# Placing the small pieces of a fused four-block kernel anew in its timetable

## The chip, the cores and the metric

The kernel runs on one core of one Trainium2 chip. The metric is the time on the device in microseconds (us), as the median of several runs. A core has five engines with a queue of instructions each: TensorE (PE in the profile; its weight loads are PEld), VectorE (DVE), ScalarE (ACT), GpSimd (POOL) and SyncE (SP), which here only issues transfers. Each engine takes its instructions in the order in which they were written; semaphores tie the engines together.

## The reference

For 16 batches of 256 tokens with 128 channels, four blocks follow one another, each with a residual and a tanh gate:

```python
x = x + tanh(g_xattn[0]) * L0_xattn(layernorm(x), ctx)   # causal self attention + attention over 1601 context rows, 16 heads of 8
x = x + tanh(g_ffn[0]) * L0_ffn(layernorm(x))            # rmsnorm, int8 activations, ternary weights, relu squared, 128->512->128
x = x + tanh(g_xattn[1]) * L1_xattn(layernorm(x), ctx)   # attention over the same 1601 context rows
x = x + tanh(g_ffn[1]) * L1_ffn(layernorm(x))            # 8 experts of 256, top 2 of the router's softmax weigh them
# inside L1_ffn
h = silu(x @ gate_w[e] + gate_b[e]) * (x @ up_w[e] + up_b[e])
y = sum_e probs[:, e] * (h @ down_w[e] + down_b[e])
```

## The kernel before

The work is cut into **slots**. A slot holds one tile of attention of one group of four heads (a job): the scores of 128 keys against 256 queries on TensorE (L1359, into a bank ST), the exponentials on ScalarE (L946), and on TensorE the products of the slot before with the values (L1380, into PV). Layer 0 has 60 slots (four groups with 13 context tiles and 2 self tiles each) and is called phase 0, layer 1 has 52 (four groups of 13) and is phase 1. Turn i runs phase 0 of batch i and then phase 1 of batch i-1, so the kernel has a period of 112 slots; phase.slot names a place, as 1.26 for slot 26 of phase 1.

Beside a slot stand other pieces:
- **maximum steps** (L1327 and L1339 on TensorE into a bank MX, L1073 and L1077 on VectorE): the row maxima that a later job's exponentials need. `maximum_steps` spreads them by the load that the other pieces put on VectorE. When a job has its maxima, GpSimd splits them (L801), the piece nT turns them (L1434), SyncE writes them out (max_rows<-nT, L679) and, two slots later, reads them into the queries' tile (QX<-max_rows, L689). The job's first score waits for that.
- **small pieces** by name, placed by the table BESIDE (L94): the context turned, its keys and values (ctxT, key, val, for layer 0 or 1), the layer norms (ln, a and b), the queries (xT, qc, q, k0, v0), the projections (yT, proj), the quantised feed forward (quant, a1T, hid, sq, ssq, a2T, ffn), the router (router, route1 to route3, prT), and the experts (gate, up, down 0 to 7, downb). Y is the division of a job's output by its sum (L1102 and L1104), with a product on TensorE ahead of it. In the kernel before, a loop puts each Y into slot 1 of the job behind it, and another loop puts the experts' pieces in the fixed cycle gate, up, down.
- **sends** of SyncE, placed by SEND_AT: keys0 and keys1 write the split keys of a layer to DRAM (key_rows<-kpart, L633, 2 x 1601 KB); keys0.0 to keys0.3 read one group's keys back in all products (KX<-key_rows, L646), after a wait for the write; q and Q do the same for queries (L656, L670). SyncE holds its whole queue while it waits for one of them.

Each engine walks through the same TIMETABLE, slot by slot. On TensorE a slot is: score, first maximum step, values of the slot before, the small pieces, further maximum steps. The banks that ScalarE empties form a ring of three, those that VectorE empties a ring of two, each filled in the order of the timetable. ScalarE's part of gate e (bias, L992, and tanh, L996) writes tiles that up e-1 reads on VectorE (L1186, L1191), so it waits for that; down e waits for up e on VectorE. The first turns and the last have places of their own (`moved_places`), and the experts of the last batch run at the end with no attention beside them.

## Time and profile before

| | us |
|---|---|
| median of 3 runs | 3579.85 (3568.36 to 3580.88) |
| profiled execution, its own time | 3577.46 |
| its span | 3575.7 |
| TensorE busy | 3186.3 (89%) |
| VectorE busy | 2783.2 (78%) |
| ScalarE busy | 2543.4 (71%) |
| GpSimd busy | 492.3 (14%) |

The shares are those of the whole span. They hide that the span has a start, 14 periods that are alike, and an end without attention. A row of the timeline gives the start and the length in us, the engine, the line, the operation with what it writes and reads, how many are merged, and in brackets the idle time ahead of it with what ended it.

### The profile page before, as it was taken

The page shows a single profiled execution, that of the slowest core. Times are in us where ns is not written, and L with a number is a line of the kernel's source. Part 1 is how long each engine was busy: PE and PEld are TensorE (multiplying, and loading weights), DVE is VectorE, ACT ScalarE, POOL GpSimd, SP SyncE. Part 2 cuts the span into 40 slices and gives each one's busy share as a digit, 9 for nine tenths or more (in the row PEclk, how much of TensorE's full clock was granted, in tenths as well). Part 3 has the DMA queues.
Part 4 walks back from the last instruction along what each step waited for, and adds up shares of the span by engine and source line. Part 5 has one row for each costly group of instructions (what it writes and reads, how often), then busy time and mean ns, then how long its engine had stood idle before and what let it go on. Part 6 is the DMA issues. An engine that isn't in the chain of part 4 may idle for free.

```text
span 3575.7 us, 113629 instructions
## 1 busy us (share of the span) xinstructions
PE 3186.3 (89%) x46796; PEld 1742.7 (49%) x46796; DVE 2783.2 (78%) x4687; ACT 2543.4 (71%) x5345; POOL 492.3 (14%) x980
## 2 busy tenths in 40 slices
PE   3878999999999899999989999998998999999886
PEld 1444454544545455554545555454454545455443
DVE  4757888888888788888878788887887888888673
ACT  1666777777777777777777777777767777776672
POOL 2111111111011111111111111111111111110100
PEclk8899999999999999999999999999999999999997
DMA  5313424222242322323332242423223233232200
GB/s 160 101 39 93 118 79 117 86 88 69 78 116 85 108 88 57 106 78 107 94 108 76 52 120 71 117 86 102 55 83 111 85 108 94 69 82 78 83 12 4
DMA packets 126580, 309.55 MB, mean 87 GB/s; under 512 B 18116, under 2 KB 76152, under 8 KB 126072
## 3 DMA queue, kind: packets, MB, share of 16 engines
q1 hardware_dynamic: 126072, 302.29, 29.6%
q8 instruction: 379, 6.21, 0.7%
q14 instruction: 129, 1.06, 0.1%
HBM read 160.08 MB, written 142.15 MB: 85 GB/s over the span
## 4 chain that ended last, share of the span: by engine, by line
PE 56%; ACT 16%; DVE 13%; DMA 7%; issue 6%; SPq 1%; POOL 1%; ACTq 0%; POOLq 0%; DVEq 0%
PE PV L1380 16%; PE ST L1359 14%; ACT probs L946 9%; PE MX L1327 9%; DVE mx L1073 9%; PE ST L1308 8%; PE MX L1308 6%; DMA key_rows<-kpart 4%; ACT wide_a L992 2%; DMA QX<-max_rows 2%; DVE wide_b L1191 1%; PE MX L1339 1%; ACT ctxT L900 1%; PE MX L1333 1%; ACT kpart L906 1%
## 5 line engine op out<-in xcount | busy, mean ns | idle before, releaser
L946 ACT ACTIVATE probs<-ST 128x512 f32<-128x512 f32 (+2 forms) x3584 | 1916.0, 587 | 693.8 <-PE ST L1359 685.7
L1073 DVE TENSOR_REDUCE mx<-MX 128x2 f32<-128x804 f32 x2048 | 1965.4, 992 | 442.4 <-PE MX L1327 426.5
L1380 PE MATMUL PV<-probs,VX 128*9 128x256 f32 x13312 | 1050.3, 387 | 1.2 <-ACT probs L946 0.6
L1359 PE MATMUL ST<-QX,KX 64*128 64x256 f32 (+1 forms) x6656 | 797.9, 315 | 200.9 <-ACT probs L946 117.6
L1327 PE MATMUL MX<-KX,QX 62*128 62x402 f32 x4096 | 843.8, 401 | 68.1 <-DVE mx L1073 31.0
L1359 PEld LDWEIGHTS ST<-QX,KX 64*128 64x128 f32 (+1 forms) x6656 | 543.5, 184 | 556.7 <-ACT probs L946 436.0
L1327 PEld LDWEIGHTS MX<-KX,QX 62*128 62x128 f32 x4096 | 406.3, 187 | 373.6 <-DVE mx L1073 209.6
L1380 PEld LDWEIGHTS PV<-probs,VX 128*9 128x9 f32 x13312 | 198.0, 88 | 315.2 <-issue 229.3
L801 POOL CAST npart<-nm 128x8 fp32r<-128x8 f32 x192 | 50.1, 261 | 1213.4 <-DVE nm L1088 858.2
L814 POOL TENSOR_SCALAR_AFFINE_SELECT probs<-probs 128x512 f32<-128x512 f32 x128 | 81.4, 636 | 723.8 <-ACT probs L946 722.0
L992 ACT ACTIVATE wide_a<-ST,bias_gu 128x256 f32<-128x256 f32 x256 | 107.3, 471 | 102.9 <-PE ST L1308 102.9
L782 POOL TENSOR_TENSOR kpart<-kpart 128x512 f32<-128x512 f32 (+1 forms) x128 | 133.2, 1041 | 333.5 <-ACT kpart L907 333.4
L1308 PE MATMUL MX<-down,wide_b 128*32 128x128 f32 x4096 | 145.3, 283 | 23.1 <-DVE wide_b L1191 22.7
L1077 DVE TENSOR_REDUCE mx<-MX 128x4 f32<-128x512 f32 x128 | 88.3, 690 | 74.4 <-PE MX L1339 73.9
L1308 PE MATMUL ST<-xnT,gate 128*32 128x256 f32 x2048 | 143.8, 393 | 1.4 <-issue 1.4
L1308 PEld LDWEIGHTS MX<-down,wide_b 128*32 128x32 f32 x4096 | 114.5, 113 | 62.1 <-DVE wide_b L1191 46.3
L1308 PE MATMUL MX<-xnT,up 128*32 128x256 f32 x2048 | 135.9, 382 | 1.7
L1191 DVE SCALAR_TENSOR_TENSOR wide_b<-MX,bias_gu,wide_a 128x256 f32<-128x256 f32 x256 | 112.1, 480 | 23.5 <-PE MX L1308 18.7
L1205 DVE SCALAR_TENSOR_TENSOR acc<-MX,wts,acc 128x128 f32<-128x128 f32 x224 | 68.2, 346 | 66.9 <-PE MX L1308 66.9
L1186 DVE SCALAR_TENSOR_TENSOR wide_a<-wide_a 128x512 f32<-128x512 f32 x128 | 88.1, 688 | 41.3 <-ACT wide_a L996 41.3
L1308 PE MATMUL ST<-wcv,ctxT 65*32 65x128 f32 (+1 forms) x3264 | 117.7, 273 | 0.5
L1308 PE MATMUL ST<-ctxT,wck 65*32 65x512 f32 (+1 forms) x1024 | 112.2, 511 | 1.8 <-ACT ctxT L900 1.7
(181 smaller groups left out, 2632.9 us busy)
## 6 DMA issues: line engine op xcount, KB each, us to landing
key_rows<-kpart SPq DMA_DIRECT2D x64, 1601.0 KB, 8.4
KX<-key_rows SPq DMA_DIRECT2D x256, 400.2 KB, 5.4
query_rows<-qpart SPq DMA_DIRECT2D x128, 256.0 KB, 2.7
QX<-query_rows SPq DMA_DIRECT2D x64, 256.0 KB, 4.1
ctx<-in_ctx SPq DMA_DIRECT2D x32, 384.0 KB
QS<-query_rows SPq DMA_DIRECT2D x32, 256.0 KB, 5.3
KS<-query_rows SPq DMA_DIRECT2D x32, 256.0 KB, 6.8
max_rows<-nT SPq DMA_DIRECT2D x384, 4.0 KB
```

The costliest lines, as they stand in the source:

```text
L782: g.tensor_tensor(kpart[1][:, s], kpart[1][:, s], kpart[0][:, s], ALU.subtract).then_inc(kparts_ready, 1)
L814: g.affine_select(out=v, in_=v, pattern=[[0, HQ], [1, P]], compare_op=ALU.is_ge, fill=0.0, base=0, channel_multiplier=-1).then_inc(masked, 1)
L946: a.activation(probs[0:rows, slot % P_RING, half * cols:(half + 1) * cols], act_bank(t, unit)[0:rows, 0:cols], ACT.Exp).then_inc(act_free, 1)
L992: last = a.activation(gb[:, f, :], act_bank(t, name)[:, f * T:(f + 1) * T], ACT.Identity, bias=bias_gu[:, n:n + 1])
L1073: v.reduce_max(mx[:, k, first:first + QT * 4 + 1:QT * 4], banks[:, :, 0:MXW[n % 4]], AX_X).then_inc(dve_free, 1)
L1077: v.reduce_max(out, banks[:, :, 0:PARTS * P].rearrange("p b (r n) -> p b r n", r=PARTS), AX_X).then_inc(dve_free, 1)
L1186: link(v.scalar_tensor_tensor(out=tg, in0=tg, scalar=1.0, in1=gb, op0=ALU.add, op1=ALU.mult))
L1191: s = v.scalar_tensor_tensor(out=hh[:, f, :], in0=dve_bank(t, name)[:, f * T:(f + 1) * T], scalar=bias_gu[:, n:n + 1], in1=tg[:, f, :], op ...
L1308: last = t_.matmul(out[at:end, :], lhsT[:, at:end], rhs, start=start, stop=stop)
L1327: last = t_.matmul(banks[:, j * CHUNK:j * CHUNK + keys], max_operand(side, h, slice(q * P, (q + 1) * P)), max_operand(KX, h, slice(at, at ...
L1359: last = t_.matmul(banks[half][0:n, pair * (T - lo):(pair + 1) * (T - lo)], score_operand(keys, h, slice(tile * P, tile * P + n)), score_o ...
L1380: last = t_.matmul(PV[32 * j:32 * j + D + 1, lo:T], vals[0:n, tile, h, :], probs[0:n, k % P_RING, at * (T - lo):(at + 1) * (T - lo)], star ...
```

## The change

Only the two tables change. Each small piece has a slot written out now, the Y pieces and the experts among them, and the loops that placed those are gone. Some sends move by a few slots. In the diff the lines of the table are cut to those that hold the experts, the outputs, the values chunks and the pieces around slot 19 of phase 1.

```diff
@@ BESIDE, phase 0 @@
-    0: ["ctxT1.0", "ln2a"], 1: ["Y1.3"], 2: ["ctxT1.1", "ln2b"], 3: ["yT1"], 4: ["proj1"], 5: ["ln3a"], 6: ["xb1"],
-    8: ["xT1", "ln3b"], 10: ["qc1"], 11: ["xT2"], 12: ["router"], 13: ["val1.0"], 15: ["key1.0"],
-    16: ["route1"], 17: ["val1.1"], 18: ["key1.1"], 19: ["val1.2", "route2"], 20: ["val1.3"], 21: ["key1.2"],
+    0: ["ctxT1.0", "ln2a", "Y1.3"], 1: ["ln2b"], 2: ["yT1"], 3: ["ctxT1.1"], 4: ["proj1"], 5: ["ln3a"], 6: ["xb1"],
+    8: ["xT1", "ln3b"], 10: ["xT2"], 12: ["qc1"], 13: ["val1.0", "router"], 14: ["route1"], 15: ["key1.0", "Y0.0"],
+    16: ["Y0.1", "val1.2"], 19: ["route2", "val1.1"], 20: ["route3", "key1.1"], 21: ["val1.3"], 22: ["key1.2"],
+    24: ["key1.3"], 28: ["gate0"], 29: ["up0"], 30: ["gate1"], 31: ["prT", "down0", "Y0.2"], 33: ["up1", "gate2"],
+    34: ["down1"], 35: ["Y0.3"], 39: ["up2"], 41: ["gate3"], 42: ["down2", "up3"], 43: ["gate4", "down3"],
+    44: ["Y0.4"], 45: ["up4"], 47: ["down4", "Y0.5"], 49: ["gate5"], 50: ["up5"], 51: ["gate6"], 52: ["down5"],
+    54: ["up6"], 56: ["gate7", "down6"], 57: ["up7"], 58: ["down7"], 59: ["downb", "Y0.6"]}, {
@@ BESIDE, phase 1 @@
-    13: ["quant0"], 14: ["k0"], 15: ["quant1"], 16: ["v0"], 17: ["key0.3"], 18: ["a1T"], 19: ["hid.0"], 21: ["hid.1"],
-    22: ["val0.0", "sq"], 23: ["val0.1"], 24: ["val0.2"], 25: ["val0.3", "ssq"], 26: ["rms1"], 28: ["quant2"], 29: ["quant3"], 30: ["quant4"],
+    0: ["ctxT0.0", "ln0a", "Y0.7"], 2: ["ln0b"], 3: ["yT0", "ctxT0.1"], 4: ["xb0"], 5: ["proj0", "key0.0"],
+    14: ["Y1.0", "k0"], 15: ["quant1"], 16: ["a1T"], 19: ["hid.0", "key0.3", "val0.0", "v0"], 21: ["hid.1"],
+    22: ["sq"], 23: ["val0.1"], 25: ["val0.3", "ssq", "val0.2"], 26: ["rms1"], 27: ["Y1.1"], 28: ["quant2"],
+    29: ["quant3", "quant4"], 31: ["quant5"], 33: ["quant6"], 35: ["a2T.0"], 38: ["a2T.1"], 42: ["ffn"], 47: ["Y1.2"]}]
-for n, slot in enumerate((27, 28, 30, 32, 33, 34, 35, 36, 38, 40, 41, 42, 43, 45, 47, 48, 49, 50, 51, 53, 55, 56, 57, 58)):
-    BESIDE[0].setdefault(slot, []).append(f"{('gate', 'up', 'down')[n % 3]}{n // 3}")
 for _layer in range(2):
     for _job in JOBS[_layer]:
-        if _job.number:
-            BESIDE[_layer].setdefault(_job.tile0 + 1, []).insert(0, f"Y{_layer}.{_job.number - 1}")
@@ SEND_AT, phase 1 @@
-    5: ["ctx1"], 11: ["q0"], 13: ["Q0", "q1"], 15: ["q2"], 17: ["keys0"], 19: ["keys0.0"], 20: ["Q1"], 23: ["Q2"],
-    28: ["keys0.1"], 40: ["keys0.2"]}]
+    5: ["ctx1"], 9: ["q0"], 11: ["q1"], 15: ["q2"], 19: ["keys0"], 20: ["Q0"], 21: ["keys0.0"], 24: ["Q1"],
+    25: ["Q2"], 28: ["keys0.1"], 40: ["keys0.2"]}]
```

What this does to the order is shown at three places. The first is SyncE's queue in phase 1 from the queries (query_rows) on to slot 28, in the kernel before:

```order
L656 DMA query_rows<-qpart 128x512 x2
L670 DMA QX0<-query_rows 32x8x256 x2
L656 DMA query_rows<-qpart 128x512 x2
L656 DMA query_rows<-qpart 128x2x256 x2
L633 DMA key_rows<-kpart0 128x2x1601
L633 DMA key_rows<-kpart1 128x2x1601
L679 DMA max_rows<-nT 8x128 x2
L646 DMA KX<-key_rows 32x2x1601 x2
L689 DMA QX1<-max_rows 2x2x256 x2
L670 DMA QS<-query_rows 32x8x256 x2
L670 DMA KS<-query_rows 32x8x256 x2
```

and now:

```order
L655 DMA query_rows<-qpart 128x512 x4
L655 DMA query_rows<-qpart 128x2x256 x2
L678 DMA max_rows<-nT 8x128 x2
L632 DMA key_rows<-kpart0 128x2x1601
L632 DMA key_rows<-kpart1 128x2x1601
L688 DMA QX1<-max_rows 2x2x256 x2
L669 DMA QX0<-query_rows 32x8x256 x2
L645 DMA KX<-key_rows 32x2x1601 x2
L669 DMA QS<-query_rows 32x8x256 x2
L669 DMA KS<-query_rows 32x8x256 x2
```

max_rows<-nT moved ahead of the key rows, QX1<-max_rows ahead of KX<-key_rows, and QX0<-query_rows from ahead of the key rows to behind them.

The second is TensorE in the same place, slots 17 to 19 of phase 1 (ctxT,wck 32x65 is key0.3, npart is nT1.2, ident_b,a is a1T, t1T,a1T is hid.0), before:

```order
L1308 MATMUL ST<-ctxT,wck 32x65 x4
L1359 MATMUL ST<-QX,KX 128x256 x4
L1327 MATMUL MX<-KX,QX 128x402 x2
L1380 MATMUL PV<-probs,VX 9x256 x4
L1434 MATMUL ST<-ident,npart 8x128 x2
L1308 MATMUL ST<-ident_b,a 32x128 x8
L1327 MATMUL MX<-KX,QX 128x402 x2
L1359 MATMUL ST<-QX,KX 128x256 x4
L1327 MATMUL MX<-KX,QX 128x402 x2
L1380 MATMUL PV<-probs,VX 9x256 x4
L1308 MATMUL MX<-t1T,a1T 32x512 x4
```

and now, slots 18 and 19 (wcv,ctxT is val0.0, wv,xnT is v0):

```order
L1433 MATMUL ST<-ident,npart 8x128 x2
L1326 MATMUL MX<-KX,QX 128x402 x2
L1358 MATMUL ST<-QX,KX 128x256 x4
L1379 MATMUL PV<-probs,VX 9x256 x4
L1307 MATMUL MX<-t1T,a1T 32x512 x4
L1307 MATMUL ST<-ctxT,wck 32x65 x4
L1307 MATMUL ST<-wcv,ctxT 32x128 x16
L1307 MATMUL MX<-wv,xnT 32x128 x8
L1358 MATMUL ST<-QX,KX 128x256 x4
```

key0.3 moved from two scores ahead of hid.0 to right behind it, and val0.0 and v0 follow it in the same slot.

The third is TensorE at the end, where the last batch's experts run alone (ident,wts is prT), before:

```order
L1308 MATMUL MX<-rwT,xnT 32x8 x8
L1497 MATMUL ST<-ident,wts 8x128 x2
L1308 MATMUL ST<-xnT,gate 32x256 x8
L1308 MATMUL MX<-xnT,up 32x256 x8
L1308 MATMUL MX<-down,wide_b 32x128 x16
L1308 MATMUL ST<-xnT,gate 32x256 x8
L1308 MATMUL MX<-xnT,up 32x256 x8
L1308 MATMUL MX<-down,wide_b 32x128 x16
```

and now:

```order
L1307 MATMUL MX<-rwT,xnT 32x8 x8
L1307 MATMUL ST<-xnT,gate 32x256 x8
L1307 MATMUL MX<-xnT,up 32x256 x8
L1307 MATMUL ST<-xnT,gate 32x256 x8
L1496 MATMUL ST<-ident,wts 8x128 x2
L1307 MATMUL MX<-down,wide_b 32x128 x16
L1307 MATMUL MX<-xnT,up 32x256 x8
L1307 MATMUL ST<-xnT,gate 32x256 x8
L1307 MATMUL MX<-down,wide_b 32x128 x16
```

The first two gates and the first up stand ahead of the routing weights now, and each further gate ahead of the down of the expert before it, but for gate5, which stays behind down4.

## Rows read from the trace of the kernel before

**Rows 1.** The head of the page.
```profile
span 3575.7 us, 113629 instructions
```

**Rows 2.** Stages (14 periods, tail): length, busy PE, PEld, DVE, ACT, POOL; granted clock.
```profile
334.00:3302.00 2968.00, 2738.81 (x40945) 1501.62 (x40946) 2418.65 (x4091) 2216.72 (x4662) 419.70 (x826) 0.99 0.32 90
3502.00:3576.00 74.00, 41.21 (x580) 27.28 (x580) 23.84 (x72) 13.43 (x29) 0.90 (x2) 0.68 0.01 3
```

**Rows 3.** The same view of two periods, A and B.
```profile
1183.60:1396.50 212.90, 196.35 (x2926) 107.62 (x2924) 172.70 (x292) 158.35 (x333) 29.90 (x59) 0.98 0.31 89
1396.50:1605.90 209.40, 193.88 (x2926) 106.51 (x2924) 172.63 (x293) 158.27 (x333) 30.43 (x59) 1.00 0.32 91
```

**Rows 4.** Timeline of TensorE around score 1.26, in A and in B.
```profile
1235.31 0.80 PE L1359 MATMUL ST<-QX,KX 64*128 64x256 f32 x4 [2.75 <-DMA QX<-max_rows]
...
1446.84 0.51 PE L1359 MATMUL ST<-QX,KX 64*128 64x256 f32 x4 [1.35 <-DMA QX<-max_rows]
...
1452.17 0.50 PE L1359 MATMUL ST<-QX,KX 64*128 64x256 f32 x4 [0.25 <-ACT probs L946]
```

**Rows 5.** Timeline of SyncE's issues around the same place, in A and in B.
```profile
1217.96 0.87 SPq L633 DMA_DIRECT2D key_rows<-kpart  x2
1219.07 2.70 SPq L679 DMA_DIRECT2D max_rows<-nT  x2
1229.13 0.79 SPq L646 DMA_DIRECT2D KX<-key_rows  x2
1229.97 1.23 SPq L689 DMA_DIRECT2D QX<-max_rows  x2
...
1430.91 0.87 SPq L633 DMA_DIRECT2D key_rows<-kpart  x2
...
1440.86 0.79 SPq L646 DMA_DIRECT2D KX<-key_rows  x2
```

**Rows 6.** Transfers: KB each, median us from issue to landing.
```profile
KX<-key_rows SPq DMA_DIRECT2D x256, 400.2 KB, 5.4
...
QX<-query_rows SPq DMA_DIRECT2D x64, 256.0 KB, 4.1
...
out_x<-acc SPq DMA_DIRECT2D x16, 128.0 KB, 2.4
```

**Rows 7.** Timeline of TensorE in A: v0, scores 1.18 and 1.20.
```profile
1214.88 0.62 PE L1308 MATMUL MX<-wv,xnT 128*32 128x128 f32 x16
...
1217.26 0.50 PE L1359 MATMUL ST<-QX,KX 64*128 64x256 f32 x4 [0.19 <-ACT probs L946]
...
1220.61 0.50 PE L1359 MATMUL ST<-QX,KX 64*128 64x256 f32 x4
```

**Rows 8.** Timeline of TensorE: waits behind ctxT0.0, ctxT1.0 and nT1.0.
```profile
1399.68 0.50 PE L1359 MATMUL ST<-QX,KX 64*128 64x256 f32 x4 [0.57 <-ACT probs L946]
...
1489.36 0.50 PE L1359 MATMUL ST<-QX,KX 64*128 64x256 f32 x4 [0.78 <-ACT probs L946]
...
1590.03 0.50 PE L1359 MATMUL ST<-QX,KX 64*128 64x256 f32 x4 [0.76 <-ACT nT L929]
```

**Rows 9.** Timeline of the tail: routing weights, first up and down, VectorE part, second down, third up.
```profile
3515.84 0.17 DVE L1181 TENSOR_TENSOR wts<-pr,r 128x16 f32<-128x16 f32 x1
...
3518.25 2.33 PE L1308 MATMUL MX<-xnT,up 128*32 128x256 f32 x16
...
3522.24 1.93 PE L1308 MATMUL MX<-down,wide_b 128*32 128x128 f32 x32 [1.66 <-DVE wide_b L1191]
...
3527.21 0.69 DVE L1186 SCALAR_TENSOR_TENSOR wide_a<-wide_a 128x512 f32<-128x512 f32 x1 [2.27 <-ACT wide_a L996]
3527.94 0.88 DVE L1191 SCALAR_TENSOR_TENSOR wide_b<-MX,bias_gu,wide_a 128x256 f32<-128x256 f32 x2
3528.96 1.94 PE L1308 MATMUL MX<-down,wide_b 128*32 128x128 f32 x32 [2.48 <-DVE wide_b L1191]
...
3532.20 1.05 PE L1308 MATMUL MX<-xnT,up 128*32 128x256 f32 x16
```

5 rows, old and new, of the table BESIDE are left out of this document.

## Prediction

> **What bounds the kernel now.** I read the split of the run by stage first, then the waits of TensorE in one batch period, then the queue that serves the longest of them, and last the tail. The span is 3575.7 us [rows 1]. The stretch from 334 to 3302 us holds 14 batch periods; TensorE is busy in 2738.8 of its 2968 us, VectorE in 2418.7, ScalarE in 2216.7 [rows 2]. So a period lasts 2968/14 = 212.0 us, and TensorE is the bound, with 229.2/14 = 16.4 us of idle time in it. The change computes the same things, so only three kinds of time can move: this idle time, time at the lower TensorE clock, and stretches in which a chain through several engines sets the pace. The third is the tail, 3502 to 3576 us, where TensorE is busy in 41.2 of 74 us at a mean granted clock of 0.68 [rows 2].
>
> Inside a period, two neighbours are compared: A, from 1183.6 us, takes 212.9 us at clock 0.98, B, from 1396.5 us, takes 209.4 us at clock 1.00 [rows 3]. Both hold one long TensorE wait, for QX<-max_rows, ahead of the first score of layer 1's third job (phase 1, slot 26): 2.75 us in A, 1.35 us in B [rows 4]. Of the 3.5 us between A and B, 1.4 are this wait and 2.1 the clock; in A the score matmuls right behind the wait take 0.80 us for four, in B 0.51. The average period, 212.0, lies 2.6 above B.
>
> Why the data is late stands in the queue of SyncE [rows 5]: key_rows<-kpart goes out at 1217.96 (call this K), then max_rows<-nT, then KX<-key_rows, which must wait for the key rows to land, at K + 11.2, and only behind it QX<-max_rows, at K + 12.0. TensorE goes on at 1235.31 = K + 17.35. It had been ready 2.75 us earlier, at K + 14.6. The key rows land by K + 10 in the better turns (in B the same two issues stand 9.95 us apart) and by K + 11.2 in the others.
>
> **Part 1: the wait at phase 1, slot 26.** The change puts keys0 from slot 17 to 19 and keys0.0 from 19 to 21, so QX<-max_rows (slot 20) is issued behind the key rows but no longer behind the KX issue that waits for them; max_rows<-nT (slot 18) now goes out ahead of the key rows. The earliest end of the transfer is the end of the key rows, K + 10; the latest is K + 11.2 plus a whole landing of the shortest kind, 2.4 us, as that of the 128 KB output [rows 6], so K + 13.6. Against that, K itself slides two slots later. The TensorE work from score 18 to score 20 (1217.26 to 1220.61, 3.35 us [rows 7]) now lies ahead of K instead of behind it, and v0, 0.62 us of matmuls [rows 7], now lies behind. TensorE is ready at K + 14.6 - 3.35 + 0.6 = K + 11.8 (the scores, values and steps of slots 20 to 25 are the same as before). The wait is between 0 and 1.8 us. I take 0.5: two thirds of the turns should land near K + 11.5, the others near K + 12.8. With a wait this short I expect the clock to stay up in three turns of four, as in B. A period is then 209.4 - 1.35 + 0.5 + 2.1/4 = 209.1 us, which saves 2.9, over 14 periods **41 us**. Bounds: a wait of 1.8 with the clock falling as now saves only 0.2 per period (3 us), no wait and no fall 3.9 per period (55 us).
>
> Here a rule of the Trainium skill speaks against the move. The trace shows that the two max_rows<-nT issues right behind the key rows take 2.70 us to get out, against 1.23 us for two QX<-max_rows later [rows 5]. The skill's page "DMA: Bandwidth & Descriptors", section "Queues, rings and completion order", says that each DMA engine consumes a ring's descriptors in ring order, so a small transfer behind 3.2 MB starts only when these engines' shares are through. By the rule the transfer ends late in the interval above, without it early; that is rival 2 below.
>
> **Part 2: idle time filled elsewhere.** The longest of the other waits come once a period, just ahead of a score and behind a slot in which ScalarE had more to do than its exponentials: 0.57 us behind ctxT0.0 at the start of phase 1, 0.78 behind ctxT1.0 at the start of phase 0, 0.76 behind gate6 and nT1.0 (slot 52) [rows 8]. The change puts TensorE work that needs no ScalarE there: Y0.7 and Y1.3 move into the two starting slots, and down5 (a down is 1.94 us of TensorE time even at the lower clock [rows 9], so it covers the wait) moves behind nT1.0. val1.2 goes into slot 16 behind key1.0 for the same reason. If these were the only effects they would return 0.57 + 0.78 + 0.76 = 2.1 us. Other moves pile work up: slot 19 of phase 1 now has hid.0, key0.3, val0.0 and v0 in a row, slot 33 of phase 0 up1 and gate2. There a gate's ScalarE work waits for the previous up's VectorE work, but gate2's own matmuls cover most of that. a1T two slots earlier stands close behind the VectorE work (quant1) that feeds it. I take a net gain of 1.3 us per period, **18 us** in 14. Bounds: -1 us (new waits outweigh) to +4 us (a quarter of the 16.4 us idle), that is -14 to +56 us. The cover of the moved pieces is the TensorE time itself: it must be paid anyway, and what it hides is ScalarE work.
>
> Maximum steps move by one slot at most and keep their number; nT and the x, ctx and q sends keep their distance to their users. Their cost is nothing by themselves: VectorE has 549 us of slack in the stretch of rows 2. The send q0 now stands at slot 9 while qc0 runs at slot 11, and q3 at 11 while qc1 runs at 12: SyncE blocks there for one or two slots, but the next transfer that TensorE waits for is behind slot 18 (phase 1) or 20 (phase 0).
>
> **Part 3: the tail.** The last batch's experts run with no attention beside them. From one down to the next it takes 3528.96 - 3522.24 = 6.72 us, and TensorE idles in 2.48 of them until VectorE has finished with the up [rows 9]: gate e's matmuls, two ScalarE passes, two VectorE operations (0.69, 0.88) and down e follow one another, and gate e+1 comes only behind down e. The change issues gate e+1 ahead of down e in six of the seven places (not between down4 and gate5). Its matmuls then run beside VectorE's 0.88, and its ScalarE passes beside down e. What is left is TensorE's own work for an expert: down, gate and up take 3528.96 to 3532.20 + 1.05, 4.3 us, and with the up at the lower clock (2.33 instead of 1.05) 5.6 us. So each place saves 1.1 to 2.4 us. I take 1.7, in six places 10 us. Besides, gate0 and up0 now stand ahead of the wait for the routing weights, ready at 3515.84 + 0.17; the first down could start after VectorE's 0.69 + 0.88 and a hand-over, at 3517.7, instead of 3522.24 [rows 9]: 4.5 us, or 3 if the lower clock stretches it. Together **15 us**, between 10 and 19.
>
> The first two batches (before 334 us) and the last full one hold no new kind of work; I give them nothing.
>
> **The sum** is made against the profiled execution, 3577.46 us for a span of 3575.7; it lies 2.4 us under the median of the runs, 3579.85, well within what they scatter. 3577.5 - 41 - 18 - 15 = **3503 us**.
>
> **The rivals.**
> 1. The filling gives nothing: new waits cancel the old ones. For it: each moved piece leaves a hole where it was. Then 3577.5 - 41 - 15 = 3521 us, and 3542 where part 1 is worth only half.
> 2. The queue is served in order and the wait stays: QX<-max_rows lands at K + 13.6, the wait is 1.8 us, the clock falls as now. Part 1 then gives 3 us, and the time is 3577.5 - 3 - 18 - 15 = 3541 us. For it speaks the slow issue behind the key rows; against it that nothing but the key rows stands ahead of it now.
> 3. A better case: the wait is gone in every turn and the filling is worth 3 us: 3577.5 - 55 - 42 - 19 = 3462 us.
> 4. Slower: the wait moves to slot 30. QX<-query_rows (Q0) now stands at slot 20 instead of 13, ahead of KX<-key_rows, and the first maximum of the next batch's layer 0, at slot 30, needs both. KX is issued at K + 10 to 11.2 and takes 5.4 us to land, 4.1 more if it queues behind Q0 [rows 6]: K + 15.4 to 20.7. In B the score of slot 30 starts 5.33 us behind that of slot 26 [rows 4], so TensorE reaches the step at K + 11.8 + 0.5 + 5.3 = K + 17.6. In the lower part of the interval there is no wait; at its end it is 3.1 us, longer than the one removed, and brings the lower clock with it. A period is then 209.4 - 1.35 + 0.5 + 3.1 + 2.1 = 213.75 us, 1.75 more than now; with 1 us of new waits besides (the end of part 2) the time is 3577.5 + 2.75 x 14 - 15 = 3601 us. The whole is slower once (w + 210.65 - 212.0 + 1) x 14 exceeds 15, so from a wait w of 1.4 us, data at K + 19.0.
> 5. The change does not do what it says, for instance because a data dependence keeps the order: the order of the instructions excludes that.
>
> **How the numbers follow.** Forecast (parts 1 to 3 as summed, 3485 to 3515) 0.35; rival 1, 0.22; rival 2, 0.15; rival 3, 0.13; rival 4, 0.12, half of it beyond +0.5%; 0.03 for something else. A measurement of this kernel can tell about 0.5% (18 us) from no change. Faster by more, below 3562: forecast, rivals 1 and 3, nearly all of 2, a little of 4: 0.82. Within: 0.10. Slower: 0.08. The range leaves out the upper half of rival 4 and the far end of rival 3: 3460 to 3560.
>
> **What would show it.** In the profile after: the wait ahead of the score at slot 26 of phase 1 at 0 to 1 us and about one period in four with a clock under 1.00 (part 1); idle time of TensorE under 14 us a period, and none of the three waits of 0.57 to 0.78 us left (part 2); the downs in the tail 4.3 to 5.6 us apart but for one pair, and a tail of some 59 us (part 3). A TensorE wait for KX or QX at slot 30, or periods still near 212 us, would prove me wrong.

## The result, and the profile after

The changed kernel takes 3420.54 us as a median against 3574.11 us for the kernel before in the same series (four runs of each). The ratio is 0.9565, with a 95% interval of 0.9527 to 0.9602: 4.4% faster, and 82 us less than forecast (3503). One of its four runs took 3670.51 us, and one of e13's below 3979.47, in a slow state with a lower clock on the whole run; such a run is in the medians given here and left out of the ratios.

The profiled execution took 3412.89 us. The head of its page:

```profile
span 3411.2 us, 113602 instructions
...
PE 3146.0 (92%) x46796; PEld 1727.2 (51%) x46796; DVE 2754.0 (81%) x4687; ACT 2539.5 (74%) x5345; POOL 486.4 (14%) x980
```

The view by stretches, as in [rows 2, 3] (length, busy PE, PEld, DVE, ACT, POOL; granted clock): two periods, all 14 periods, the tail.

```profile
1139.00:1342.30 203.30, 194.52 (x2926) 106.75 (x2924) 170.75 (x292) 158.05 (x333) 29.56 (x59) 0.99 0.34 93
1342.30:1544.60 202.30, 193.34 (x2926) 106.40 (x2924) 170.68 (x292) 158.12 (x333) 29.57 (x59) 1.00 0.34 94
329.30:3171.80 2842.50, 2712.34 (x40943) 1493.61 (x40944) 2390.32 (x4090) 2213.35 (x4662) 413.34 (x826) 1.00 0.34 94
3365.00:3411.00 46.00, 28.00 (x580) 18.55 (x580) 23.15 (x72) 13.52 (x30) 0.90 (x2) 0.92 0.02 5
```

A period is 2842.5/14 = 203.04 us instead of 212.0, with (2842.5 - 2712.34)/14 = 9.3 us of TensorE idle time instead of 16.4. Where the 164.5 us of span went:

| stretch | before | after | change | predicted |
|---|---|---|---|---|
| 14 periods | 2968.0 | 2842.5 | -125.5 | -59 |
| tail | 74.3 | 46.5 | -27.8 | -15 |
| up to turn 1; last batch with attention (two stretches) | 334.2; 101.9 and 97.3 | 329.3; 98.8 and 94.0 | -11.3 | 0 |

Within a period the trace can be cut by slots, each slot beginning with its first exponential on ScalarE. The table has the mean over turns 3 to 13 in us, for both kernels and for the experiments below (period: all 14; tail: from the last slot to the end).

| kernel | 1.0-12 | 1.13-28 | 1.29-51 | 0.0-26 | 0.27-59 | period | tail |
|---|---|---|---|---|---|---|---|
| before | 26.13 | 30.77 | 34.75 | 50.01 | 70.17 | 212.00 | 74.3 |
| after | 24.58 | 27.95 | 35.30 | 47.54 | 67.67 | 203.04 | 46.5 |
| e1_phase0 | 26.35 | 30.97 | 34.77 | 47.54 | 67.77 | 207.35 | 47.2 |
| e2_phase1 | 24.91 | 27.82 | 35.32 | 49.96 | 70.21 | 208.27 | 74.4 |
| e3_one_send | 26.14 | 27.97 | 34.81 | 49.99 | 70.14 | 209.24 | 66.8 |
| e4_q0_ahead | 24.59 | 27.90 | 34.56 | 47.52 | 67.72 | 202.25 | 47.2 |
| e5_experts | 26.33 | 31.00 | 34.74 | 49.53 | 69.46 | 211.03 | 47.2 |
| e6_outputs | 26.83 | 31.27 | 34.70 | 49.97 | 71.52 | 214.28 | 67.0 |
| e7_tail | 26.14 | 30.89 | 34.76 | 49.97 | 70.21 | 212.18 | 47.2 |
| e10_cycle | 26.41 | 30.87 | 34.74 | 49.78 | 73.88 | 215.53 | 70.6 |
| e11_late_slots | 26.33 | 30.68 | 34.81 | 49.56 | 68.76 | 209.89 | 46.5 |
| e12_early_slots | 26.13 | 31.04 | 34.85 | 47.95 | 69.85 | 209.68 | 70.6 |
| e14_three_fills | 27.26 | 30.76 | 34.77 | 50.15 | 69.63 | 212.65 | 68.3 |
| e15_old_outputs_again | 24.60 | 27.96 | 35.10 | 47.69 | 69.13 | 204.43 | 47.3 |
| e8_best | 24.58 | 27.87 | 34.30 | 47.52 | 67.87 | 202.06 | 44.8 |

Two columns hold more than the edit that is tested. The stretch 1.13-28 takes 30.7 to 31.3 us in kernels that change nothing in it, by how long the wait at slot 26 and the lower clock behind it happen to last. And the tail of the old order takes 66.8 to 74.4 us in kernels whose tail is the same. The granted clock goes with it, 0.75 in e3's tail and 0.68 in that of the kernel before [rows 2], so that the 27 us which the profiles show for the new order are 20 to 28, by the tail with which it is compared. The new order takes 46.5 to 47.3 us wherever it is used. The tail of e3, with the old order, and that of e7_tail, which has the new order there alone:

```profile
3460.00:3527.00 67.00, 35.80 (x580) 22.95 (x580) 23.83 (x72) 13.97 (x31) 0.90 (x2) 0.75 0.01 3
...
3503.10:3550.30 47.20, 28.66 (x580) 18.89 (x580) 23.18 (x72) 13.87 (x31) 0.90 (x2) 0.88 0.02 5
```

Part 1 is the second column and the third: -2.82 us at the old wait, +0.55 behind it. All else in a period, which the prediction put at -1.3, is 26.13 + 50.01 + 70.17 - 24.58 - 47.54 - 67.67 = 6.5 us.

**Part 1 in the trace.** TensorE at slots 26 and 30 of phase 1, turn 6, and slot 30 of turn 5 (start, us, engine, line, operation, count, idle before and what ended it):

```profile
1390.12 0.50 PE L1358 MATMUL ST<-QX,KX 64*128 64x256 f32 x4 [0.18 <-DMA QX<-max_rows]
...
1396.75 0.45 PE L1326 MATMUL MX<-KX,QX 62*128 62x402 f32 x2 [0.81 <-DMA KX<-key_rows]
...
1193.75 0.45 PE L1326 MATMUL MX<-KX,QX 62*128 62x402 f32 x2 [1.23 <-DMA KX<-key_rows]
...
1195.31 1.04 PE L1379 MATMUL PV<-probs,VX 128*9 128x256 f32 x8
```

SyncE's issues in turn 6:

```profile
1376.60 0.63 SPq L678 DMA_DIRECT2D max_rows<-nT  x2
1378.95 0.90 SPq L632 DMA_DIRECT2D key_rows<-kpart  x2
1379.89 2.14 SPq L688 DMA_DIRECT2D QX<-max_rows  x2
1382.14 2.44 SPq L669 DMA_DIRECT2D QX<-query_rows  x2
1389.94 0.77 SPq L645 DMA_DIRECT2D KX<-key_rows  x2
```

K is 1378.95. The score of slot 26 resumes at K + 11.2, 0.18 us late; its wait is 0.14 us on average against 2.06 before. The two 4 KB reads are in by K + 11.1 to 11.3 in every turn in which TensorE waits for them. They do not need the whole of the key rows to be in. In turn 4 (K = 973.05) the score goes on at K + 11.2, and the KX issue, which waits for the key rows, goes out only at K + 11.9:

```profile
984.27 0.50 PE L1358 MATMUL ST<-QX,KX 64*128 64x256 f32 x4 [0.23 <-DMA QX<-max_rows]
...
984.94 0.77 SPq L645 DMA_DIRECT2D KX<-key_rows  x2
```

In the place of the old wait TensorE waits at slot 30 for KX, 0.84 us on average, until K + 17.8 in turn 6. Behind 1.23 us of it, in turn 5, the granted clock falls: values matmuls of 0.62 us take 1.04. That happens in 3 of the 14 periods; before, the clock fell near slot 26 in 13 of 14.

**Part 2 in the trace.** Per period, TensorE had 10.3 waits of over 0.5 us that sum to 8.1 us, and has 1.9 that sum to 1.4. The waits of 0.15 to 0.5 us changed little, from 6.6 to 5.8 us in all. These three of the kernel before (slots 9 and 10 of phase 1, slot 22 of phase 0) are as long as those of [rows 8], and the prediction did not count them:

```profile
1415.33 0.50 PE L1359 MATMUL ST<-QX,KX 64*128 64x256 f32 x4 [0.55 <-ACT probs L946]
...
1417.73 0.50 PE L1359 MATMUL ST<-QX,KX 64*128 64x256 f32 x4 [0.73 <-ACT probs L946]
...
1318.57 0.39 PE L1434 MATMUL ST<-ident,npart 128*8 128x128 f32 x4 [0.21 <-ACT kpart L907]
1319.65 0.50 PE L1359 MATMUL ST<-QX,KX 64*128 64x256 f32 x4 [0.69 <-ACT nT L929]
```

The same places now, the last with key1.2 (1.07 us of matmuls) right behind nT0.4:

```profile
1360.38 0.50 PE L1358 MATMUL ST<-QX,KX 64*128 64x256 f32 x4 [0.43 <-ACT probs L945]
...
1362.18 0.50 PE L1358 MATMUL ST<-QX,KX 64*128 64x256 f32 x4 [0.20 <-ACT probs L945]
...
1266.71 0.39 PE L1433 MATMUL ST<-ident,npart 128*8 128x128 f32 x4
1266.88 1.07 PE L1307 MATMUL ST<-ctxT,wck 65*32 65x512 f32 x8
1267.88 0.50 PE L1358 MATMUL ST<-QX,KX 64*128 64x256 f32 x4
```

Two of the three places that the prediction did count are filled only in part. At slot 0 of phase 1 stand Y0.7's product on TensorE and, on ScalarE, what it reads:

```profile
1342.33 1.09 ACT L945 ACTIVATE probs<-ST 128x512 f32<-128x512 f32 x2 [1.25 <-PE ST L1358]
1343.30 0.38 ACT L934 COPY yt<-PV 128x256 f32<-128x256 f32 x1
...
1343.83 0.34 PE L1307 MATMUL MX<-pick_y,yt 128*32 128x36 f32 x16 [0.35 <-ACT yt L934]
1344.09 0.51 PE L1358 MATMUL ST<-QX,KX 64*128 64x256 f32 x4
```

An output's product needs a copy by ScalarE, and that stands behind the slot's two exponentials: the product that should fill the wait waits itself. Of the 0.57 us 0.35 are left here, and of the 0.78 us at slot 0 of phase 0, which is the same, 0.45.

**Part 3 in the trace.** Downs in the tail, and the up and gate between the first two:

```profile
3380.45 1.08 PE L1307 MATMUL MX<-down,wide_b 128*32 128x128 f32 x32 [0.92 <-DVE wide_b L1190]
3381.32 1.07 PE L1307 MATMUL MX<-xnT,up 128*32 128x256 f32 x16
3382.18 1.07 PE L1307 MATMUL ST<-xnT,gate 128*32 128x256 f32 x16
3383.95 1.08 PE L1307 MATMUL MX<-down,wide_b 128*32 128x128 f32 x32 [0.70 <-DVE wide_b L1190]
...
3394.37 1.08 PE L1307 MATMUL MX<-down,wide_b 128*32 128x128 f32 x32 [1.53 <-DVE wide_b L1190]
...
3399.65 1.08 PE L1307 MATMUL MX<-down,wide_b 128*32 128x128 f32 x32 [1.61 <-DVE wide_b L1190]
```

From down to down 3.50 us instead of 6.72 [rows 9], and 5.28 over the one place that is not interleaved. A down takes 1.08 us instead of 1.93: the granted clock of the tail is 0.92 instead of 0.68 [rows 2].

### The profile page after: what moved, and what is told of

Same layout as the page of the kernel before. It is cut to its first block, busy times and chain, and to the rows that moved or that the text cites. A ratio compares the mean times of both kernels' runs of the same rounds, so it can differ in the third digit from the quotient of the medians.

```text
span 3411.2 us, 113602 instructions
## 1 busy us (share of the span) xinstructions
PE 3146.0 (92%) x46796; PEld 1727.2 (51%) x46796; DVE 2754.0 (81%) x4687; ACT 2539.5 (74%) x5345; POOL 486.4 (14%) x980
## 4 chain that ended last, share of the span: by engine, by line
PE 63%; ACT 14%; DMA 8%; DVE 8%; issue 6%; POOL 1%; SPq 0%; DVEq 0%; ACTq 0%; POOLq 0%
PE PV L1379 19%; PE ST L1358 16%; PE MX L1326 11%; ACT probs L945 9%; PE ST L1307 7%; PE MX L1307 6%; DMA key_rows<-kpart 5%; DVE mx L1072 4%; DMA KX<-key_rows 3%; ACT wide_a L991 1%; PE MX L1338 1%; PE MX L1332 1%; DVE wide_b L1190 1%; POOL probs L813 1%; ACT kpart L905 1%
## 5 line engine op out<-in xcount | busy, mean ns | idle before, releaser
L1379 PE MATMUL PV<-probs,VX 128*9 128x256 f32 x13312 | 1037.1, 383 | 1.6 <-issue 0.7
L800 POOL CAST npart<-nm 128x8 fp32r<-128x8 f32 x192 | 37.3, 194 | 1153.1 <-DVE nm L1087 874.8
L1307 PE MATMUL ST<-xnT,gate 128*32 128x256 f32 x2048 | 135.1, 381 | 0.0
L1307 PEld LDWEIGHTS ST<-wcv,ctxT 65*32 65x32 f32 (+1 forms) x3264 | 94.1, 111 | 17.1 <-ACT kpart L906 3.1
```

Source lines behind the costliest of these rows:

```text
L1307: last = t_.matmul(out[at:end, :], lhsT[:, at:end], rhs, start=start, stop=stop)
L1379: last = t_.matmul(PV[32 * j:32 * j + D + 1, lo:T], vals[0:n, tile, h, :], probs[0:n, k % P_RING, at * (T - lo):(at + 1) * (T - lo)], star ...
```

## The experiments

Each ratio is against runs of the kernel before on the same chip, with its 95% interval; the slots are in the table above. The diffs are cut: each shows some of the slots that move, put together on a line, and `...` stands for the others. Where a piece moves, `maximum_steps` also spreads the maximum steps anew. The theory at first was that each phase and the tail give their own share, independent of each other, and the rivals that they meet in the queues or the clock.

**Each phase alone.** e1_phase0 has the new table of phase 0 alone, e2_phase1 the new table and sends of phase 1 alone.

```diff
# e1: BESIDE of phase 0
-    16: ["route1"], 17: ["val1.1"], 18: ["key1.1"], 19: ["val1.2", "route2"], 20: ["val1.3"], 21: ["key1.2"],
+    16: ["Y0.1", "val1.2"], 19: ["route2", "val1.1"], 20: ["route3", "key1.1"], 21: ["val1.3"], 22: ["key1.2"],
...
# e2: BESIDE and SEND_AT of phase 1
-    5: ["ctx1"], 11: ["q0"], 13: ["Q0", "q1"], 15: ["q2"], 17: ["keys0"], 19: ["keys0.0"], 20: ["Q1"], 23: ["Q2"],
+    5: ["ctx1"], 9: ["q0"], 11: ["q1"], 15: ["q2"], 19: ["keys0"], 20: ["Q0"], 21: ["keys0.0"], 24: ["Q1"],
...
```

> The new table for phase 0 alone (experts and outputs of layer 0 included), phase 1 and the sends as before. Theory F (most of the gain is idle time of TensorE that other pieces fill, in both phases): the stretches of phase 0 lost 5.0 us a period between the two profiles, so 14 x 5.0, 28 us of the tail and some 3 at the ends come off 3574: 3473 us. Theory Q (the gain is the wait at slot 26 of phase 1 with its lower clock; filling is worth about 1 us a period as I had predicted): 3574 - 28 - 10 = 3536 us, the wait at slot 26 being untouched here in either theory.

> The new table for phase 1 and the new sends, phase 0 as before. Theory F: the stretches of phase 1 lost 3.8 us a period, so 3574 - 53 - 5 = 3516 us, and with e1 the two gains add up to the whole 154 us. Theory Q: nearly all of the gain that is not in the tail stands here, 126 us, so 3448 us.

e1: 3479.67 us, ratio 0.9735 (0.9708 to 0.9761). e2: 3515.17 us, 0.9834 (0.9815 to 0.9852). Against 3574.23 that is 94.5 and 59 us, together 154, what the whole change gives. As far as the times can tell, the phases do not help or hinder each other, and phase 0, in which the prediction saw little beside the tail, has most of it.

**The wait at slot 26 by one send alone.** In the kernel before, keys0.0 (the KX issue that holds SyncE's queue) goes two slots later.

```diff
-    17: ["keys0"], 19: ["keys0.0"], 20: ["Q1"], 23: ["Q2"],
+    17: ["keys0"], 20: ["Q1"], 21: ["keys0.0"], 23: ["Q2"],
```

> The kernel before with one send moved, keys0.0 from slot 19 to slot 21 of phase 1, so that QX<-max_rows no longer stands behind the wait for the key rows but directly behind the key rows themselves. Theory 1 (the SyncE queue made the data late): the wait at slot 26 goes from 2.06 us to under 0.3, the lower clock goes with it, 2.06 + 1.6 us a period: 3574 - 50 = 3524 us. Rival (ring order: the small transfer crawls behind 3.2 MB anyway and lands as late as K + 13.6 with K unmoved; TensorE is ready at K + 14.6, so the wait would vanish too) differs only in the landing; a second rival, that the lower clock belongs to the light work of slots 26 to 34 and not to the wait, gives 3574 - 29 = 3545 us with the clock still falling once a period.

3536.1 us, ratio 0.9888 (0.9867 to 0.9909): 38 us, of which theory 1 had 50. The period is 209.24. The view by stretches over the 14 periods, then SyncE's issues and the score of slot 26 in this kernel, turn 5:

```profile
333.60:3262.90 2929.30, 2720.64 (x40946) 1494.06 (x40944) 2416.05 (x4090) 2214.49 (x4662) 425.29 (x826) 1.00 0.32 91
...
1206.30 0.87 SPq L634 DMA_DIRECT2D key_rows<-kpart  x2
1207.41 2.81 SPq L680 DMA_DIRECT2D max_rows<-nT  x2
1216.75 1.24 SPq L690 DMA_DIRECT2D QX<-max_rows  x2
...
1219.78 0.86 SPq L647 DMA_DIRECT2D KX<-key_rows  x2
...
1220.88 0.50 PE L1360 MATMUL ST<-QX,KX 64*128 64x256 f32 x4
```

The score starts at K + 14.6 with no wait, as the prediction had read it off the kernel before, and the clock does not fall in any of the 14 periods, so the second rival, a clock that falls with the light work of slots 26 to 34, is out. The wait and its clock cost 2.8 us a period, which part 1 had at 2.9. QX<-max_rows goes out at K + 10.45, since it waits for max_rows<-nT, which had been queued behind the key rows from K + 1.1 on. By the Trainium skill ("DMA: Bandwidth & Descriptors", section "Queues, rings and completion order"), an engine consumes a ring's descriptors in ring order. This trace agrees as far as it shows: the 4 KB are in 9.3 us after their issue began, at K + 10.45, about when the 3.2 MB ahead of them are (K + 11.2 in [rows 5]), and in the changed kernel those of QX<-max_rows are in by K + 11.2. What the prediction added in rival 2, a whole landing more behind the key rows, did not come. So the queue's order was hardly a loss: TensorE is ready at K + 11.0 in turn 6 and waits 0.14 us on average.

**The new wait at slot 30.** In the changed kernel Q0 goes ahead of the key rows again.

```diff
-    19: ["keys0"], 20: ["Q0"], 21: ["keys0.0"],
+    17: ["Q0"], 19: ["keys0"], 21: ["keys0.0"],
```

> The changed kernel with the send Q0 in slot 17 of phase 1 instead of 20, so ahead of the key rows. Theory 1 (the new wait of 0.84 us at slot 30 comes from KX<-key_rows queueing behind QX<-query_rows): it falls under 0.3 us, KX<-key_rows lands 2 to 3 us earlier, 3420 - 14 x 0.8 = 3409 us. Rival (it comes from K alone, two slots later than before): the wait stays, 3420 us.

3405.27 us, ratio 0.9526 (0.9508 to 0.9543). The time that TensorE waits for KX at slot 30 falls from 0.86 to 0.24 us a period (turns 3 to 13), the clock falls in one period instead of three, and the stretch 1.29-51 is back at 34.56 us. It is rival 4's mechanism, at 0.7 to 0.8 us a period: the 512 KB of QX<-query_rows queue ahead of KX.

**The experts and the outputs of phase 0, each alone.** e5_experts moves gates, ups, downs and prT, e6_outputs moves the Y pieces of both phases.

```diff
# e5
-    26: ["prT"], 27: ["gate0"], 28: ["up0"], 30: ["down0"], 32: ["gate1"], 33: ["up1"], 34: ["down1"], 35: ["gate2"],
+    28: ["gate0"], 29: ["up0"], 30: ["gate1"], 31: ["prT", "down0"], 33: ["up1", "gate2"], 34: ["down1"],
...
# e6
-    1: ["Y1.3"], 14: ["Y0.0"], 29: ["Y0.2"], 31: ["Y0.3"], 46: ["Y0.5"],
+    0: ["Y1.3"], 15: ["Y0.0"], 31: ["Y0.2"], 35: ["gate2", "Y0.3"], 47: ["down4", "Y0.5"],
...
# e6, phase 1
-    1: ["Y0.7"], 40: ["Y1.2"]
+    0: ["Y0.7"], 47: ["Y1.2"]
```

> The kernel before with only the experts' pieces (gate, up, down, prT) at their new slots. Theory F (idle time filled between neighbours): the stretch of slots 27 to 59 of phase 0 lost 2.5 us a period and the tail 28 us, so 3574 - 35 - 28 - 2 = 3509 us, the tail about 46 us long. Rival (the outputs Y, moved in the same stretch, bring half of it): 3574 - 17 - 28 = 3529 us.

> The kernel before with only the outputs (Y0.0 to Y0.7, Y1.0 to Y1.3) at their new slots. Theory F, from the waits of 0.57 and 0.78 us at the starts of the phases that Y0.7 and Y1.3 move into, and 0.41 at downb: 1.5 us a period, 3574 - 21 = 3553 us. Rival (a moved output only shifts the hole): 3574 us within 0.2%.

e5: 3537.65 us, ratio 0.9898 (0.9875 to 0.992), of which 27 us are the tail by the profiles; a period gains 1.0. e6: 3602.34 us, 1.0081 (1.0055 to 1.0108), slower by 2.3 us a period: 0.7 in slots 0 to 12 of phase 1, where Y0.7 is (see e14 below), 1.35 in slots 27 to 59 of phase 0, and 0.5 in 1.13-28, where it changes nothing. All four values were too low. In slots 27 to 59, where both edits move pieces, the two would cost 0.6 us together by the table, while the changed kernel gains 2.5 there: inside the phase the gains do not add up. One of the new waits of e6 is at slot 45, where the outputs' load on VectorE has pushed the maximum step away from beside up4, and the values matmuls come upon GpSimd's causal mask:

```profile
1370.38 0.41 PE L1381 MATMUL PV<-probs,VS 128*9 128x128 f32 x8 [0.38 <-POOL probs L815]
```

**The order of the experts.** e10_cycle has e5's slots, but the old cycle gate, up, down in them.

```diff
-    28: ["gate0"], 29: ["up0"], 30: ["gate1"], 31: ["prT", "down0"], 33: ["up1", "gate2"], 34: ["down1"],
+    26: ["prT"], 28: ["gate0"], 29: ["up0"], 30: ["down0"], 31: ["gate1"], 33: ["up1", "down1"], 34: ["gate2"],
...
```

> As e5, the same 24 slots, but filled in the old cycle gate, up, down (prT back in slot 26). Theory I (the interleaving is what fills, since it puts a gate, whose work is ScalarE's, next to a down or up, whose work is VectorE's): no gain in the periods, and none in the tail: 3574 us. Rival (the spacing of the slots is what fills): 3574 - 35 = 3539 us, the tail unchanged at 74.

3630.13 us, ratio 1.0163 (1.0135 to 1.0191): against e5, the stretch 0.27-59 is 4.4 us longer. Neither value had that: I had expected it to be no slower than before. Two of its downs on TensorE, each behind its own up, and scores near them:

```profile
1349.65 0.50 PE L1360 MATMUL ST<-QX,KX 64*128 64x256 f32 x4 [1.03 <-ACT probs L947]
...
1352.72 1.08 PE L1309 MATMUL MX<-down,wide_b 128*32 128x128 f32 x32 [1.16 <-DVE wide_b L1192]
...
1374.08 1.08 PE L1309 MATMUL MX<-down,wide_b 128*32 128x128 f32 x32 [1.32 <-DVE wide_b L1192]
...
1377.99 0.50 PE L1360 MATMUL ST<-QX,KX 64*128 64x256 f32 x4 [0.69 <-ACT probs L947]
```

These four waits come in every period and sum to 4.2 us; e5 has none over 0.3 us in these places. So the same slots that gain with the new order lose with the old one: a down in the slot of its own up, or in the slot behind it, waits for VectorE. The run does not part two things, whose pieces share a slot and how far a down stands behind its up.

**The two halves of phase 0.** e11_late_slots has the new slots 27 to 59 (experts and outputs together), e12_early_slots the new slots 0 to 26.

```diff
# e11
-    27: ["gate0"], 28: ["up0"], 29: ["Y0.2"], 30: ["down0"], 31: ["Y0.3"], 32: ["gate1"], 33: ["up1"], 34: ["down1"],
+    28: ["gate0"], 29: ["up0"], 30: ["gate1"], 31: ["prT", "down0", "Y0.2"], 33: ["up1", "gate2"], 34: ["down1"], 35: ["Y0.3"],
...
# e12
-    16: ["Y0.1", "route1"], 17: ["val1.1"], 18: ["key1.1"], 19: ["val1.2", "route2"], 20: ["val1.3"], 21: ["key1.2"],
+    16: ["Y0.1", "val1.2"], 19: ["route2", "val1.1"], 20: ["route3", "key1.1"], 21: ["val1.3"], 22: ["key1.2"],
...
```

> The kernel before with the new places of slots 27 to 59 of phase 0 alone: experts, outputs Y0.2 to Y0.6 and downb together, slots 0 to 26 and phase 1 as before. The experts' places alone gave -1.0 us a period, the outputs' alone +2.5, the whole new phase 0 -4.65. Theory I (experts and outputs were placed with each other in view): slots 27 to 59 fall from 70.2 to 67.8 us, 2.4 a period or 34 us, the tail 27 us: 3513 us, ratio 0.983. Rival S (what makes them fit is what the earlier slots do to the maximum steps and to the queues): slots 27 to 59 stay within 1 us of before: 3534 us or more.

> The counterpart: the kernel before with the new places of slots 0 to 26 of phase 0 alone (values chunks, route pieces, qc1 and xT2, Y1.3 and Y0.0), experts and the outputs from Y0.2 on in their old places. Theory I: slots 0 to 14 fall by 1.0 us and slots 15 to 26 by 1.5, slots 27 to 59 stay as before: 2.5 us a period, 3540 us, ratio 0.990. Rival S: the early places work only through slots 27 to 59, or with the experts moved: under 1 us a period, 3562 us or more; or, if they help the old experts too, 5 us a period, 3505.

e11: 3512.81 us, ratio 0.9842 (0.9822 to 0.9863). e12: 3536.61 us, 0.9906 (0.9878 to 0.9934). 59 and 35 us make the 94 of e1. The total of e11 is theory I's. In the table its slots 27 to 59 gain only 1.4 us, not 2.4, but that mean holds two turns in which slots 35 and 36 take 7.35 and 8.42 us instead of the 3.57 of seven other turns. TensorE stands there for 1.69 and 3.20 us, the profile shows nothing that it waits for, and the clock is lower behind it (values matmuls of 1.04 us):

```profile
2377.82 0.58 PE L1340 MATMUL MX<-KS,QS 62*128 62x128 f32 x3 [3.20 <-issue]
```

Such stops come in other kernels too, of up to 1.1 us in the kernel before and one of 3.03 in e5; what they are stays open. The median over turns 3 to 14 leaves them out, and for slots 27 to 59 it is 69.88 us before, 67.55 after, 67.62 in e11, 68.60 in e5, 71.19 in e6, 69.80 in e12 and 68.59 in e15. So e11 gains 2.3 there, as theory I had it, and rival S is out. The outputs' move costs 1.3 us a period in these slots with the old places of the experts (before to e6) and gains 1.0 with the new ones (e5 to e11).

**The outputs put back in the changed kernel.**

```diff
-    0: ["ctxT1.0", "ln2a", "Y1.3"], 15: ["key1.0", "Y0.0"], 31: ["prT", "down0", "Y0.2"], 35: ["Y0.3"], 59: ["downb", "Y0.6"]
+    1: ["Y1.3", "ln2b"], 14: ["Y0.0", "route1"], 29: ["Y0.2", "up0"], 31: ["Y0.3", "prT", "down0"], 59: ["Y0.6", "downb"]
...
```

> The changed kernel with the outputs alone put back: each Y in slot 1 of the job behind it, ahead of the slot's other pieces. Theory I: the outputs' delay pays only with the new places of the experts, so going back costs 1 to 2.5 us a period in slots 27 to 59 of phase 0: 3434 to 3455 us. Rival O: the delay of the outputs is a loss wherever the experts stand (it cost 2.5 us a period in the kernel before), so going back gains as much: about 3385 us. Third: it makes no difference (3420 us), and what the outputs' delay cost before was a clash with the old gates.

> The kernel with the outputs alone put back once more, for its trace, since that of the first was taken at a clock of 0.66 throughout. It measured 3430 us, 10 more than the changed kernel, between the theories. Expected: slots 27 to 59 of phase 0 some 0.7 us longer than in the changed kernel (67.7), most of it TensorE waiting at the end of slot 59, where the output stands ahead of downb again (0.42 us there in the kernel before), and at slot 46; time 3425 to 3440 us. If the 10 us lie in phase 1 instead (Y0.7, Y1.2), slots 27 to 59 stay at 67.7.

e13: 3430.39 us, ratio 0.9606 (0.9589 to 0.9622). e15, the same kernel for its trace: 3437.36 us, a single run. Its period is 1.4 us longer than the changed kernel's, all of it in slots 27 to 59 (1.0 by the medians above): I had expected 0.7. So theory I's direction is right and its size at the low end.

**The fillings that part 2 named, alone.**

```diff
-    0: ["ctxT1.0", "ln2a"], 1: ["Y1.3"], 16: ["Y0.1", "route1"], 19: ["val1.2", "route2"], 50: ["down5"], 51: ["gate6"],
+    0: ["ctxT1.0", "ln2a", "Y1.3"], 16: ["Y0.1", "route1", "val1.2"], 19: ["route2"], 51: ["gate6"], 52: ["down5"],
# phase 1
-    0: ["ctxT0.0", "ln0a"], 1: ["Y0.7"],
+    0: ["ctxT0.0", "ln0a", "Y0.7"],
```

> The kernel before with the moves that part 2 of the prediction named, and no other: Y0.7 to slot 0 of phase 1, Y1.3 to slot 0 of phase 0, down5 behind nT1.0 in slot 52, val1.2 to slot 16. They were taken to carry part 2 (1.3 of at most 2.1 us a period), while the changed kernel's periods fell by some 6.8 us outside part 1. Theory P (the fillings work as reckoned, what was missed is other waits): 1.3 to 2.1 us a period, 3542 to 3554 us. Theory M (in the trace of the changed kernel 0.35 and 0.45 us of new waits stand in the same two starting slots, so the outputs only shift those two waits; the fill at 52 and in 16 works): 0.7 to 1.2 us a period, 3555 to 3562 us. Third: nothing, 3572 us.

3573.51 us, ratio 1.0003 (0.9989 to 1.0017): nothing, as the third outcome had it. In the trace a period is 0.65 us longer, and the tail happens to be at 68.3 us. Slots 50 to 52 gain 0.45 us, down5's filling. val1.2 fills 0.49 us in slot 16 and leaves 0.63 in 19, where it was. Y0.7 in slot 0 does harm, seen at two turns (phase 1, slots 0 to 12, stretches and then TensorE):

```profile
1392.10:1418.70 26.60, 23.86 (x283) 11.34 (x279) 20.28 (x36) 21.83 (x49) 8.37 (x13) 1.00 0.14 44
1812.60:1840.20 27.60, 24.93 (x283) 12.01 (x279) 20.53 (x36) 21.87 (x50) 8.38 (x13) 0.94 0.13 41
...
1814.13 0.34 PE L1309 MATMUL MX<-pick_y,yt 128*32 128x36 f32 x16 [0.67 <-ACT yt L936]
1814.40 0.80 PE L1360 MATMUL ST<-QX,KX 64*128 64x256 f32 x4
```

The product waits 0.67 us for ScalarE's copy, and in 7 of the 14 periods the clock falls right behind it (four score matmuls take 0.80 us instead of 0.50). e6, with the same two moves, has the same 0.67 us and a fall there in 5 of 14. In the changed kernel the product waits 0.35 us and the clock stays up. One difference is a maximum step: `maximum_steps` puts one of 0.45 us into slot 0 of phase 1 in the changed kernel and none in e6 and e14. So e14 is not the fillings alone, but it gives nothing of the 1.3 to 2.1 us a period that the prediction's accounting had.

**The tail alone.** The new order of the experts, in the last batch only.

```diff
     return moved
+# ahead of it, for the last batch: gate0 27, up0 28, gate1 29, prT 30, down0 31, up1 32, gate2 33, down1 34, ...
```

> The kernel before with the new order of the experts' pieces for the last batch alone, which runs without attention. Theory T (order and clock feed each other: with TensorE busier, its clock stays at the higher level and a place falls from 6.7 to 3.5 us): the tail falls from 74 to 46 us, 3574 - 28 = 3546 us. My predicted sizes: 3574 - 15 = 3559 us.

3551.25 us, ratio 0.9933 (0.9908 to 0.9957), 25 us less with nothing else changed. The interval holds both theory T's time and that of my predicted sizes; the trace decides, with a tail of 47.2 us at a clock of 0.88 and 3.5 us from down to down, as theory T had it.

**A version that beats both.** e4's edit, and in the last batch gate5 ahead of down4.

```diff
-    19: ["keys0"], 20: ["Q0"], 21: ["keys0.0"],
+    17: ["Q0"], 19: ["keys0"], 21: ["keys0.0"],
...
+    move((NB + 1, 0), (NB + 1, 0), {"gate5": 46})
```

> The changed kernel with two edits: Q0 (QX<-query_rows) sent from slot 17 of phase 1 instead of 20, and in the last batch alone gate5 placed ahead of down4. The first edit alone took 15 us from the changed kernel. Theory: the one pair of downs in the tail that was left uninterleaved (5.28 us apart) comes to the 3.47 us of the others, 1.8 us less, so about 3403 us, tail 45 us. Rival: gate5's ScalarE part then waits for something else and the pair stays above 5 us: 3405, as with the first edit alone. Both lie far below the changed kernel's 3420.

3400.37 us, ratio 0.9522 (0.9508 to 0.9536), 20 us below the changed kernel's median. The tail is 44.8 us, 1.7 less than in the changed kernel and 2.4 less than in e4. Against the changed kernel the intervals of the ratios touch, but the trace has the gain: 1.0 us a period and 1.7 in the tail. The gain over e4 is too small for the times to tell (ratios 0.9526 and 0.9522); it stands in the trace of the tail.

## Why the prediction missed

**Bound and accounting.** TensorE is the bound in both kernels, and its busy time in a period hardly moved (195.6 to 193.7 us, by the clock). The three kinds of time that the prediction named are the ones that moved: of the 9.0 us that a period lost, 7.1 are idle time of TensorE and 1.9 its busy time, which is shorter where the clock is higher.

**Part 1: right in mechanism, -41 us predicted, some -32 measured.** The removal of the wait is worth 2.8 us a period (predicted 2.9; e3 gives the same by another edit). Where TensorE had to wait, the data came at K + 11.1 to 11.3 (taken: K + 11.5 to 12.8). The step that failed is that nothing comes in its place: slot 30's wait (rival 4), which the forecast put at nothing, takes 0.55 back in the stretch 1.29-51. It is 0.84 us on average against rival 4's end of 3.1, and a wait there had been named as a sign of being wrong. Rival 2 is out: the data lands about with the key rows (K + 10.5 to 11.9), not 2.4 us behind them. Three clock falls in 14 periods, about one in four, was the number foretold, but that is luck: they sit at slot 30, and at slot 26, of which it was said, there is none. The lower bound of part 1 does not follow from its own terms either: 209.4 - 1.35 + 1.8 + 2.1 = 211.95, which saves 0.05 us a period and not 0.2.

**Part 2: the failed step.** It gave 1.3 us a period where 6.5 came, outside its own upper bound of 4. Two things were wrong. First, it called three waits the longest of the others and summed those; there were ten of over 0.5 us a period, 8.1 us in all with slot 26's, and some 25 smaller ones that sum to 6.6. Its upper bound, a quarter of the idle time, had no row behind it; the change took 7.1 of the 16.4 us, 1.9 of them at slot 26. Second, the step "TensorE work that needs no ScalarE" was false for Y0.7 and Y1.3: their product reads yt, a ScalarE copy. e14 shows what the named fillings do in the kernel before: 0.45 us gained at down5, nothing at val1.2, a loss at Y0.7, no gain in sum. What gained is what the prediction passed over: the early slots of phase 0 (2.5 us a period, 2.1 of them by e12 alone), the experts and outputs together (2.5, 2.3 by e11), and slots 0 to 12 of phase 1 (1.55, which no run takes apart). Two of its statements on the other moves did not hold. "Other moves pile work up" was held to be a cost: e5 has the piled slots of the experts and gains, and e10 shows that this hangs on the order. And of the maximum steps it said that "their cost is nothing by themselves": in e6 their new places leave waits at slot 45 and at slot 0 of phase 1. How much each single piece gives was not taken apart further.

**Part 3: right in mechanism, a term mis-sized.** A place saves 3.2 us (6.72 to 3.50), not 1.7. The two ends of the bound were built with an up at one of the two clocks, and the down at the lower one in both; with TensorE less often idle the clock rose to 0.92, and down, up and gate take 1.08 + 1.07 + 1.07 plus 0.7 of waiting, less their overlap. Six places at 3.2 us are 19 us; the first down comes 15.8 us behind the start of the tail instead of 20.8, and the seventh place saves 1.4: some 25.6 of the 27.8 us. Part of it is the tail that was compared: the old order took 66.8 us in e3, where its clock was 0.75.

**Ends: given nothing, 11 us.** They run on the same tables, and their 224 slots are two periods, which would be 18 us at the periods' gain. Only the 3 us of the last 52 slots come again in every kernel with the experts' new slots (e1, e5, e11). The rest of the 11 us is hardly more than such stretches scatter: the first takes 329.3 us here and 332.7 in e8, which has the same tables there, and that of 101.9 us took 100.2 in e7.

**Rivals and chances.** Rival 3, "filling is worth 3 us", lay nearest and had 0.13; even its 3462 us is 41 over the result. The side was right, the range of 3460 to 3560 too high. Of the signs named, the wait at slot 26 and idle time under 14 us (9.3) came. Waits of 0.35 and 0.45 us are left in two of the three places, and the downs stand 3.5 us apart and not 4.3 to 5.6.

## What to carry to other kernels

Where one engine is the bound and takes its work in order, count all of its waits over a threshold in a period before judging a reordering, not the longest few: here ten waits, of 0.5 to 2 us on average, held half of the idle time, and the change left two. Ask of each piece that is to fill a wait what it reads itself, from which engine and behind what; a piece that reads what the busy engine has yet to write leaves part of the wait (0.35 and 0.45 us of 0.57 and 0.78) or adds to it (0.67). Pieces that share a slot should be of different chains (here a gate of one expert beside the up or down of another), and moves must be tried together, as the outputs' move costs 1.3 us a period in slots 27 to 59 alone and gains 1.0 there with the experts'. And look at single turns before reading a mean: two stops of TensorE made 2.3 us look like 1.4.
